# Feed-forward stage: the difference of the two look-up values on GpSimd, and VectorE's bit operations first in its step

### What is the reference?

```python
_PWL_X = jnp.linspace(-4.0, 4.0, 33)                      # knots 0.25 apart
_PWL_Y = 0.5 * _PWL_X * (1.0 + jax.lax.erf(_PWL_X / jnp.sqrt(2.0)))

def pwlin_gelu_basic(x, bits_in, bits_out):
    xq = float2fix(x, bits_in)                            # round to multiples of 2^-8
    y = jnp.interp(xq, _PWL_X, _PWL_Y)
    y = jnp.where(xq > 4.0, xq, jnp.where(xq < -4.0, 0.0, y))
    return float2fix(y, bits_out)

def _L1_ffn_ref(x, w1, b1, w2, b2):
    h = float2fix(jnp.einsum('bsd,df->bsf', x, w1) + b1, 8)
    h = float2fix(pwlin_gelu_basic(h, 8, 8), 8)
    return float2fix(jnp.einsum('bsf,fd->bsd', h, w2) + b2, 8)

...
x = x + _L1_ffn_ref(_layernorm(x), L1_ffn_w1, L1_ffn_b1, L1_ffn_w2, L1_ffn_b2)
```

### What was edited?

VectorE's `ff_diff` stays for the last pair only. For the other seven pairs GpSimd subtracts, in its own queue between the normalisations of the pairs. In VectorE's step the bit operations of the next pair come first.

```diff
@@ VectorE
             def feed(k):
-                if k < NITEM:
-                    ff_diff(k)
-                    ff_rise(k)
                 if 1 <= k and k + 1 < NITEM:
                     ff_knots(k + 1)
+                if k == NITEM - 1:
+                    ff_diff(k)
                 if k < NITEM:
+                    ff_rise(k)
                     ff_y(k)
                 if k + 3 < NITEM:
                     ff_low(k + 3)
@@ GpSimd
             feed(3)
             rstds(NPAIR - 1, 3)
-            for g in range(4, NPAIR):
-                feed(g)
+
+            def ff_diff(k):
+                m = ITEMS[k][1] * P * FC
+                s = k % 2
+                hold(pool, "ghi_done", k + 1)
+                pool.tensor_tensor(rise[:, s, 0:m], rise[:, s, 0:m], low[:, s, 0:m],
+                                   ALU.subtract).then_inc(S["diff3_ready"], 1)
+
+            for k in range(NITEM - 1):
+                ff_diff(k)
+                if k + 4 < NPAIR:
+                    feed(k + 4)
```

### What did one profiled run look like?

The page is one execution under the profiler, slowest core; times in us unless marked ns, Lnnn a source line. Parts: engine busy times, 40 slices in busy tenths (PEclk is TensorE's granted clock), DMA queues, the critical chain, the costliest instruction groups (busy, mean ns, idle before and its releaser), DMA issues.

```text
span 352.3 us, 8257 instructions
## 1 busy us (share of the span) xinstructions
PE 264.8 (75%) x2762; PEld 223.2 (63%) x2762; DVE 259.0 (74%) x684; ACT 174.1 (49%) x383; POOL 179.5 (51%) x234
## 2 busy tenths in 40 slices
PE   5688578887787969959999999723754576587954
PEld 4587455665566948839999987422533355487854
DVE  5899769999998387524666755665766766999992
ACT  3668466666662051225666644403322236568761
POOL 2545727898875017187776705476755345430000
PEclk9989969999999566978999999955555559999998
DMA  7115300103101100012443451111110000000001
GB/s 250 52 32 197 159 2 4 60 3 87 31 0 33 32 1 0 0 32 67 107 106 96 98 72 40 37 30 40 45 30 22 16 2 0 2 1 31 17 31 45
DMA packets 14145, 16.78 MB, mean 48 GB/s; under 512 B 2288, under 2 KB 11504, under 8 KB 13984
## 3 DMA queue, kind: packets, MB, share of 16 engines
q1 hardware_dynamic: 11840, 11.72, 10.7%
q0 software_dynamic: 2272, 4.66, 6.1%
HBM read 11.72 MB, written 4.65 MB: 46 GB/s over the span
## 4 chain that ended last, share of the span: by engine, by line
DVE 39%; PE 22%; issue 19%; POOL 12%; DMA 4%; ACT 2%; DVEq 0%; SPq 0%; POOLq 0%; ACTq 0%
POOL arena_f L1766 5%; DVE arena_f L1232 5%; DVE xn L1164 4%; POOL arena_f L1774 4%; DVE rowmax L1222 4%; DVE arena_f L1608 3%; DMA arena_f<-xn_rows,ids 3%; DVE arena_f L1627 2%; PE ps L455 2%; DVE moments L1148 2%; POOL rstd L1676 2%; PE ps L578 2%; DVE arena_f L1598 2%; PE ps L442 2%; DVE xT_lo L1169 2%
## 5 line engine op out<-in xcount | busy, mean ns | idle before, releaser
L1766 POOL DMA_INDIRECT arena_f<-xn_rows,ids x39 | 37.1, 950 | 13.4 <-issue 13.4
L1774 POOL DMA_INDIRECT arena_f<-y_rows,slot_u x32 | 31.7, 992 | 20.1 <-DMA y_rows<-arena_f 11.4
L1676 POOL TENSOR_TENSOR rstd<-veps,minus_half 128x2 f32<-128x2 f32 x32 | 22.9, 715 | 29.9 <-DVE veps L1157 26.9
L1169 DVE TENSOR_TENSOR xT_lo<-ps,xT_hi 128x128 fp32r<-128x128 f32 (+1 forms) x63 | 21.5, 342 | 15.4 <-ACT xT_hi L974 7.1
L336 PE MATMUL ps<-xT_hi,w_hi 128*128 128x256 f32 x48 | 15.9, 332 | 13.1 <-issue 7.5
L1164 DVE TENSOR_SCALAR xn<-x,mv,rstd 128x128 f32<-128x128 f32 x32 | 16.1, 571 | 11.2 <-POOL rstd L1676 10.9
L629 PE MATMUL ps<-down_x,arena_f 128*128 x156 | 23.9, 275 | 0.1
L1427 DVE TENSOR_TENSOR arena_f<-arena_f,ps 128x176 f32<-128x176 f32 x39 | 13.2, 338 | 13.5 <-ACT arena_f L980 10.1
L909 ACT ACTIVATE arena_f<-arena_f 128x1024 f32<-128x1024 f32 x16 | 16.9, 1057 | 12.1 <-DVE arena_f L1232 12.1
L904 ACT COPY arena_f<-ps 128x512 f32<-128x512 f32 x32 | 17.4, 589 | 10.4 <-PE ps L455 10.4
L1222 DVE TENSOR_REDUCE rowmax<-ps 128x8 f32<-128x512 f32 x32 | 20.5, 682 | 1.4 <-PE ps L442 1.4
(11 more groups left out here) (204 smaller groups left out, 925.1 us busy)
## 6 DMA issues: line engine op xcount, KB each, us to landing
y_rows<-arena_f SPq DMA_DIRECT2D x39, 64.0 KB
arena_f<-in_moe SPq DMA_DIRECT2D x4, 496.0 KB, 3.9
down_x<-in_down SPq DMA_DIRECT2D x1, 1408.0 KB, 7.9
arena_f<-in_ctx SPq DMA_DIRECT2D x8, 128.0 KB, 2.3
xn_rows<-xn_all SPq DMA_DIRECT2D x4, 256.0 KB, 3.3
out<-x SPq DMA_DIRECT2D x8, 128.0 KB, 1.9
x<-in_x SPq DMA_DIRECT2D x1, 768.0 KB, 6.2
arena_f<-xn_rows,ids POOLq DMA_INDIRECT x39
```

The costliest lines, as they stand in the source:

```text
L1169: return dve.tensor_tensor(out, src, high.bitcast(F32), ALU.subtract).then_inc(S[done], 1)
L1676: pool.tensor_tensor(rstd[:, cols], veps[:, cols], minus_half[:], ALU.pow).then_inc(S[f"rstd{norm}"], 1)
L1766: pool.indirect_dma_start(xg[:, b % 4], None, xn_d, bass.IndirectOffsetOnAxis(ap=ids[:, b:b + 1], axis=0)).then_inc(S[f"xg_in{b % 4}"], 16)
L1774: pool.indirect_dma_start(y_g[:, j], None, y_d, bass.IndirectOffsetOnAxis(ap=slot_u[:, j:j + 1], axis=0)).then_inc(S[f"yg_in{g % 2}"], 16)
```

### How long did it take before?

| | before |
|---|---|
| median of 3 runs | 353.19 us (351.79 to 354.33) |
| profiled execution: time, span | 354.3 us, 352.3 us |
| busy share of the span: PE, DVE, ACT, POOL | 75%, 74%, 49%, 51% |
| DVE busy in 320 to 330 us | 9.83 of 10 us |
| ACT, PE, POOL busy in 320 to 330 us | 7.79, 8.41, 0.00 of 10 us |
| granted TensorE clock in 300 to 340 us | 1.00 |

### What did the forecast say?

VectorE was taken to set the feed-forward pace, its floor falling from 5.60 to about 4.3 us a step. 353.2 - 3 (later steps) + about 0.3 (stretched VectorE work) gave 350.5 us, range 346 to 356 us.

### Did it help?

New time over old: 1.0171, so slower.

The change makes the kernel slower: 359.34 us (357.31 to 359.61, 4 runs) against 352.92 us (351.79 to 354.33, 4 runs), ratio 1.0171 with a 95% interval of 1.0125 to 1.0218. The profiled execution after took 357.3 us, the one before 354.3 us. Single executions were disturbed and ran some per cent longer (two of four with the unused subtractions, one of four with the move alone, some of the kernel before, and the profiled one of the repeated kernel, 368.4 us); their times are left out, and from the last only distances inside the stage are read, which need not be those of an undisturbed one.

What follows compares the result with a forecast made beforehand.

Steps and rivals of the forecast that it cites:

- VectorE bounds the stage: Feed-forward stage: VectorE works almost without a gap, 5.60 us a step; ScalarE waits 8.9 us for its bit operations.
- GpSimd's subtraction alone at an estimated 2.5 us: GpSimd's difference of 128x1024 with VectorE idle, estimated from 1.30 us for 128x512.
- About 4 us in the step: GpSimd's difference beside VectorE's work, between look-up and multiplication: about 4 us, as the engines hinder each other.
- First steps of about 6 us or a little more: Steps while GpSimd also normalises pairs 4 to 7, about 2 us each; first multiplication about 1 us earlier, used up.
- about 0.3 of stretched VectorE work: Loss term in the sum: VectorE's operations slowed beside GpSimd's, about 0.3 us over the kernel.
- Later steps of 4.5 to 4.9 us: Steps where GpSimd needs only its difference: 4.5 to 4.9 against 5.6 us, over three or four steps, saving about 3 us.
- The other side, near 359 us: Every difference slowed 2.26 times to 5.5 us; with 2.2 us normalising, four steps at 7.7 us; slower by over 1%: 0.23.
- The reordering: VectorE's bit operations moved ahead in its step, so the look-ups of the next pair start earlier; no cost booked.

Runs made afterwards that it cites:

- the unused subtractions: Kernel before, plus seven GpSimd subtractions of 128x1024 on weights nobody writes any more, results read by nobody; 368.04 and 367.89 us.
- the move alone: Changed kernel with VectorE's old order (multiplication, bit operations, sum), the differences of seven pairs still on GpSimd; 361.12 us, ratio 1.0191.
- the repeated kernel: The changed kernel itself profiled once more, with nothing altered; its profiled execution was disturbed, 368.4 us.

### Why was the prediction wrong?

The forecast was 350.5 us, a gain of about 2.5 us, with a range of 346 to 356 us; the kernel took 359.3 us, 6.4 us more than before.

The main cause: GpSimd's subtraction of 128x1024 lasts about 2.4 us, and while it reads SBUF, VectorE's operations with two SBUF inputs, and its bit operations, do not start. In the feed-forward stage VectorE hardly rests (9.83 of 10 us busy before), so a subtraction nearly always holds one up: the residual (the addition of the result to `x`, 128x256) took 2.29 us instead of 0.42, the sum (the addition of the lower look-up value, 128x1024) up to 3.42 us instead of 1.22. VectorE lost 9.0 us of differences and gained 12.8 us of stretched operations, and the steps became 4.6 us longer in all. Seven subtractions of this size, with an output that nobody reads, put beside the kernel before, made it about 14 us slower (368.0 us), 2 us each. The changed kernel with GpSimd's reading cut to 8 of 1024 columns, and memsets that keep the hand-over as long (2.8 us on average), took 350.5 us, 8.9 us less than with the whole subtraction.

- VectorE bounds the stage: right. Its time set the step (from one pair to the next) of 5.60 us, and ScalarE waited for the bit operations; that wait fell from 8.9 to 4.8 us.
- GpSimd's subtraction alone at an estimated 2.5 us: right, 2.36 us. About 4 us in the step: too much, 2.77 us on average, 3.1 us at most.
- First steps of about 6 us or a little more, with the first multiplication 1 us earlier: it came 0.5 us earlier, and from sum to sum these steps lasted 6.5 to 7.1 us against 5.6 to 6.0.
- The step that failed: the forecast booked "about 0.3 of stretched VectorE work". I had the collision in hand, a GpSimd scaling of 1.38 us instead of 0.61 beside VectorE, and booked it as a slower GpSimd. It goes both ways: the engine whose instruction is under way keeps the memory, and the other waits, whichever it is. Each subtraction lost 0.4 us by it on average (2.77 against 2.36), and VectorE about 1.8 us (12.8 us over seven of them). The term measured 12.8 us, not 0.3. The trace before had the sign. There GpSimd ran two instructions, the centring of a pair and its scaling. The multiplication that began at 307.66, beside the end of the centring, took 1.45 us instead of 1.22; the scaling came at 308.20 and waited for the multiplication; and the bit operation of 309.03 waited for the scaling, 1.10 us instead of 0.69. VectorE paid 0.64 us for two GpSimd instructions of 0.61 us each. I put the 1.45 us down to the scaling, which began only after the multiplication, and left the 1.10 us out. The centring, and the bit operation, in the kernel before:

```profile
307.26 0.77 POOL L1688 TENSOR_TENSOR xn<-x,mv 128x256 f32<-128x256 f32 x1 [3.51 <-PE ps L790]
```

```profile
309.03 1.10 DVE L1598 TENSOR_SCALAR arena_f<-arena_f 128x1024 int32<-128x1024 int32 x1
```

- Later steps of 4.5 to 4.9 us, from which the whole gain was to come: they came out at 6.22 to 6.26 us. With the subtraction cut to 8 columns and a hand-over of about 1 us they were 4.40 us, so the floor was estimated well; what was missing was the blocking.
- The other side, near 359 us, had the right time for a wrong reason, and that is luck: it took GpSimd for the bottleneck, each subtraction at 5.5 us. They took 2.77 us, and GpSimd waited 13.2 us for ScalarE's look-ups.
- The reordering: I gave it no cost. With all differences on VectorE it cost 1.8 us (355.3 us), 0.6 us of it in the steps: the sum now follows at once on the multiplication that it reads. With the differences on GpSimd it is needed: in the old order VectorE stood idle for about 2.4 us before five multiplications, and the kernel took 361.1 us.

By the Trainium skill, page SBUF — State Buffer, section "SBUF: two separate sides", the port pair that VectorE and GpSimd share is "an exclusive lock, not a bandwidth split", held for the whole instruction. The runs agree: with the subtraction cut into four pieces of 128x256 no VectorE operation was stretched by more than 0.6 us, and a GpSimd instruction of 128x256 took 0.61 us alone.

TensorE's clock is not the cause. It fell to half after idle gaps of 5.0 and 2.4 us in the early steps; with idle matmuls in the gaps it stayed at full speed there, VectorE's steps took as long as without them, and the kernel took 360.4 us. It counts at the end only: the last back projection at reduced or full clock moved the distance between the last two residuals between 2.4 us (granted clock 1.00) and 4.4 us (0.52) over the kernels profiled. The two profiled executions differ in that by 1.6 us, in favour of the change, which is why they lie only 3.0 us apart. Where the other executions of the two kernels stood in this was not seen; so what lies between the 4.6 us of the steps and the median's 6.4 us stays open.

### What carries over to other kernels?

Before work is moved from a full VectorE to GpSimd, ask which of VectorE's operations will run beside it. If they have two inputs in SBUF or are fast forms like the bit operations here, the move costs VectorE up to GpSimd's whole time, about 2 us against the 1.3 us saved; a busy share of 51% on GpSimd is then no free capacity. When two engines collide in a trace, add up the stretch on both, and of every operation that touches the overlap.

### What did the runs show of the hardware that I had not expected?

- A VectorE operation of 128x256 took 0.42 us alone and up to 2.58 us behind a GpSimd subtraction, yet the low part (`xT_lo`, 128x256), with one input in PSUM, took 0.42 us beside one.
- The waiting operation counts as busy: VectorE showed 9.90 of 10 us busy in 320 to 330 us of the slower kernel, and only the mean durations by line gave the waits away (the residual, 1163 against 419 ns).
- 72 GpSimd memsets of one column each, 2.1 to 2.6 us together, stretched VectorE's bit operations from 0.69 to as much as 1.73 us, but not the residuals, at 0.41 to 0.42 us.
